# Attention output turned on VectorE straight out of PSUM, and row maxima placed in z's bank

## The chip, the cores and the metric

The kernel runs on one core of a Trainium2 chip. The metric is the device time of one execution in microseconds (us). TensorE (PE) multiplies, VectorE (DVE), ScalarE (ACT) and GpSimd (POOL) do the element-wise work, SyncE (SP) issues most DMAs. Each engine takes its instructions in program order; semaphores hold one engine for another.

## What is computed

Three patch embeddings, one attention layer with residual, one mixture-of-experts layer with residual. Cut to what matters here:

```python
h = concat_i(patches_i(x) @ W_i.T + b_i + pos_i + scale_emb_i)       # (16, 221, 128)
z = layernorm(h)                                                     # z, h per batch: 221 x 128
q, k, v = split(z @ w_qkv.T)                                         # 8 heads of 16
attn = softmax(q @ k.T / sqrt(16))                                   # per head 221 x 221
h = h + (attn @ v) @ w_agg.T + b_agg
y = sum_k w_k * (gelu(layernorm(h)[token] @ w1[e]) @ w2[e])          # 1024 tokens, top 2 of 8 experts
h = h + y
```

## The kernel before

All programs for the engines are written out by hand, one loop over c from -2 to 16 on each. One pass of it is a round. Round c does the attention of batch c, the beginning of batches c+1 and c+2 (turns, projections, statistics) and the end of batch c-1 (product with the probabilities, normalising, output projection, residual). Patch products of the second half of the batch fill TensorE in rounds -2 to 5 after the table PLAN (`tok_some`); rounds 7 to 14 carry the 23 expert tiles, three a round (`zs_turn`, `hidden`, `down`), with n = c - 7. The copy of the expert output out of PSUM, `y_evac(n - 1)`, and the wait of `hidden(n, 1)` for it exist from n = 1 on.

PSUM is short: s_ps has four banks for the scores, m_ps three, e_ps one. In m_ps, bank 0 holds q, then v, then the product with the probabilities; bank 1 holds h, the placed maxima, k, and hidden layers of experts; bank 2 holds z, the turned output and the output projection. Whoever writes a bank waits for its last reader.

TensorE's order in a round: `s1(c, 0)` (scores for the row maxima, query rows 0 to 127), `z_turn(c+1)`, `hidden(n, 0)`, `pv(c-1)` (32 matmuls at L1044), `hidden(n, 1)`, patches, `s1(c, 1)`, `o_turn(c-1)` (four transposes at L1058), `hidden(n, 2)`, `project_q(c+1)` (L962), `h_turn(c+2)`, patches, `place_max(c)` (L1016), `zs_turn(n+1)` (L1083), patches, `s2(c, 0)` (scores again, key by query, minus the maxima, L987 and L1031), `project_k(c+1)` (L972), `on_turn(c-1)` (two transposes at L1064 and L1065), patches, `down(n, 0)`, `s2(c, 1)`, `aggregate(c-1)` (L1069), `down(n, 1)`, `project_v(c+1)`, `down(n, 2)`, patches. `s2(c, 1)` waits for the first two exponentials (probs_ready), since it overwrites their banks.

ScalarE's order: `zT_copy`, gelus, `o_raw_copy` (L517), `q_high`, `h_copy` (L487), in expert rounds a table load, `nmaxT_copy` (L505), two exponentials (L511), `k_high`, `oT_copy` (L521), two exponentials. VectorE's order: two maxima (L739), patch evacuation, `ffn_z`, `y_evac` (L811), two maxima, `norm(c-1)` (L747, L752), `zsT_evac`, `q_low`, statistics, `k_low` (L724), `ln_z`, `v_copy`, `residual(c-1)`.

The output of `pv` has head and channel on partitions and tokens on columns. Before, ScalarE copies it to o_raw, TensorE turns it, VectorE divides by the sums, TensorE turns it back, ScalarE copies it to o_T, which `aggregate` takes.

Of the kernel before, what the change touches and what calls it, by code (L numbers as in the profile page):

```python
# [147 lines left out]
def build(nc, x0, x1, wt, pos, bias, wqkv, wagg, bagg, consts, ew, ei, w1, w2, z0, out):  # L148
    with ExitStack() as ctx:
# [35 lines left out]
        o_raw = sb("o_raw", [P, 2, N])  # L185
        warm = sb("warm", [P, 1])
        rden = sb("rden", [P, 2, HEADS])
        o_sb = sb("o_sb", [P, 2, P])
        o_T = sb("o_T", [P, N])
# [40 lines left out]
        with nc.sbuf_tensor("x_lo0", x_shape(0), F32R) as x_lo0, \  # L230
# [248 lines left out]
        def _(act):  # L479
# [50 lines left out]
            def load_table(func):  # L530
                s.activation(warm[:], c_sb[:, C_SGN:C_SGN + 1], func)  # L531
# [70 lines left out]
        def _(dve):  # L602
            v = nc.vector
            v.memset(m_ps[:], 0.0).then_inc(psum_set, 1)
# [136 lines left out]

            def norm(b):
                dve.wait_ge(o_turned, b + 1)
                for t in range(2):
                    n = TILE_N[t]
                    o = m_ps[0:n, 2, 256 * t:256 * (t + 1)].rearrange("p (h e) -> p h e", e=32)
                    v.reciprocal(rden[0:n, t, :], o[:, :, DH]).then_inc(rden_ready, 1)  # L747
                dve.wait_ge(rden_ready, b * 2 + 2)
                for t in range(2):
                    n = TILE_N[t]  # L750
# [130 lines left out]
        def _(pe):  # L881
# [259 lines left out]
            for c in range(-2, BATCH + 1):  # L1141
# [22 lines left out]
                if behind:  # L1164
                    o_turn(c - 1)
# [111 lines left out]
```

## Time and profile before

| what | value |
|---|---|
| runs | 327.64 us median of 3 (325.01 to 327.82) |
| profiled execution | 327.83 us, its span 326.0 us |
| mean granted TensorE clock | 0.93 |
| busy: PE, DVE, ACT, POOL | 280.6, 179.3, 152.5, 94.0 us |
| instructions: PE, DVE, ACT | 3051, 416, 250 |

The profile is of one execution. Times of a row are its start, counted from the span's start, and its length; the end of a matmul is modelled, so the next one may start before it. What follows "[" is how long the engine was idle before the row, and which engine's instruction released it. The granted clock is 1.00 at 2.4 GHz and 0.50 at 1.2 GHz. The span falls into a prologue (loads and patches of the first eight batches, until about 61 us), the rounds 0 to 15 (until about 303 us), and a tail.

### The profile page before, as it was taken

How to read it: one execution, taken by the hardware profiler on the slowest of the kernel's cores; microseconds unless marked ns; L12 is line 12 of the kernel's file. 1: busy time of each engine (PE TensorE's matmuls, PEld its weight loads, DVE VectorE, ACT ScalarE, POOL GpSimd, SP SyncE). 2: the span in 40 equal slices, each digit the busy share in tenths (PEclk: the TensorE clock that was granted, in tenths of full speed). 3: DMA queues.
4: the chain of work that ended last, by engine and by line, in shares of the span. 5: the costliest groups of instructions: out<-in, count | busy, mean ns of one | idle time of the engine just before them, and what ended most of it. 6: DMA issues, size and time to landing. Idle time of an engine off the chain costs nothing.

```text
span 326.0 us, 7492 instructions
## 1 busy us (share of the span) xinstructions
PE 280.6 (86%) x3051; PEld 228.9 (70%) x3051; DVE 179.3 (55%) x416; ACT 152.5 (47%) x250; POOL 94.0 (29%) x148
## 2 busy tenths in 40 slices
PE   6699999499999999996889898989898989896620
PEld 6588986377777888875678787878787868684310
DVE  2782654837385686776735646454555554534260
ACT  3650502143525436356475756666656665643200
POOL 3000003010264646648122525151515150302000
PEclk9799999699999999999999999999999989987555
DMA  6999019500000001001110101010101000000321
GB/s 203 389 377 338 0 25 349 144 2 2 0 20 14 25 7 31 21 13 42 42 27 24 43 24 41 25 45 16 49 16 43 16 26 14 26 13 21 111 73 43
DMA packets 18356, 22.32 MB, mean 68 GB/s; under 512 B 2331, under 2 KB 14339, under 8 KB 18291
## 3 DMA queue, kind: packets, MB, share of 16 engines
q1 hardware_dynamic: 16563, 19.24, 18.3%
q0 software_dynamic: 1760, 2.60, 2.7%
q8 instruction: 25, 0.41, 0.5%
q14 instruction: 8, 0.07, 0.1%
HBM read 17.42 MB, written 5.95 MB: 72 GB/s over the span
## 4 chain that ended last, share of the span: by engine, by line
PE 71%; DVE 7%; ACT 7%; DMA 7%; issue 3%; POOL 1%; SPq 1%; POOLq 0%; DVEq 0%; ACTq 0%
PE s_ps L901 11%; PE s_ps L987 11%; PE e_ps L901 9%; PE e_ps L1114 7%; PE m_ps L1044 5%; PE m_ps L972 5%; PE m_ps L1100 4%; PE m_ps L962 4%; DVE nmax L739 4%; ACT L531 3%; DMA g_sb<-y_rows 3%; PE s_ps L1031 3%; PE m_ps L1058 2%; PE e_ps L1100 2%; DMA x_raw<-x 2%
## 5 line engine op out<-in xcount | busy, mean ns | idle before, releaser
L739 DVE TENSOR_REDUCE nmax<-s_ps 128x4 fp32r<-128x884 f32 (+1 forms) x64 | 65.9, 1070 | 26.9 <-PE s_ps L987 26.9
L511 ACT ACTIVATE probs<-s_ps 128x888 f32<-128x888 f32 (+1 forms) x64 | 54.7, 905 | 26.5 <-PE s_ps L1031 26.5
L449 POOL DMA_INDIRECT y_rows<-y_sb,idx_u x23 | 22.7, 989 | 65.7 <-DVE y_sb L811 61.2
L724 DVE TENSOR_TENSOR k_lo<-m_ps,k_hi 128x442 fp32r<-128x442 f32 x16 | 9.9, 619 | 40.1 <-ACT k_hi L500 40.1
L409 POOL TENSOR_TENSOR var_eps<-mv,eps_t 128x2 f32<-128x2 f32 x16 | 3.1, 194 | 97.2 <-DVE mv L706 97.1
L1044 PE MATMUL m_ps<-probs,v_aug 93*32 93x221 f32 (+1 forms) x512 | 28.8, 366 | 0.7 <-ACT probs L511 0.7
L1114 PE MATMUL e_ps<-w_sb,hidT 128*128 x184 | 25.4, 283 | 0.0
L438 POOL DMA_INDIRECT z_slots<-z,slot_u x20 | 22.3, 1117 | 6.0 <-issue 4.6
L987 PE MATMUL s_ps<-k_hi,q_a 32*128 32x222 f32 (+1 forms) x256 | 18.8, 312 | 5.8 <-DVE nmax L739 5.4
L1114 PEld LDWEIGHTS e_ps<-w_sb,hidT 128*128 128x128 f32 x184 | 23.2, 198 | 0.1
L1031 PE MATMUL s_ps<-nmaxT,sel_r 32*128 32x222 f32 (+1 forms) x256 | 19.4, 290 | 4.3 <-ACT nmaxT L505 4.2
L987 PE MATMUL s_ps<-q_a,k_hi 32*128 32x222 f32 (+1 forms) x256 | 20.9, 316 | 1.9 <-ACT probs L511 1.9
L1044 PEld LDWEIGHTS m_ps<-probs,v_aug 93*32 93x32 f32 (+1 forms) x512 | 15.6, 113 | 9.0 <-issue 1.0
L987 PEld LDWEIGHTS s_ps<-k_hi,q_a 32*128 32x128 f32 (+1 forms) x256 | 11.9, 172 | 12.7 <-DVE nmax L739 7.8
L531 ACT ACT_TABLE_LOAD x16 | 20.5, 1283 | 0.3
L495 ACT ACTIVATE q_a<-m_ps,c_sb 128x442 fp32r<-128x442 f32 x16 | 10.1, 629 | 22.0 <-PE m_ps L962 22.0
L491 ACT COPY zT<-m_ps 128x221 f32<-128x221 f32 x16 | 5.5, 344 | 31.1 <-PE m_ps L954 31.1
L987 PE MATMUL s_ps<-q_a,k_lo 32*128 32x222 f32 (+1 forms) x256 | 18.4, 276 | 0.0
L972 PE MATMUL m_ps<-zT,wqkv_sb 128*128 128x221 f32 x64 | 17.8, 404 | 0.0
L901 PE MATMUL s_ps<-x_hi,w_hi 128*128 128x248 f32 (+2 forms) x64 | 13.4, 366 | 4.5 <-ACT w_hi L536 4.5
L987 PEld LDWEIGHTS s_ps<-q_a,k_hi 32*128 32x128 f32 (+1 forms) x256 | 11.7, 172 | 7.7 <-issue 3.0
L731 DVE COPY v_aug<-m_ps 128x256 f32<-128x256 f32 x16 | 6.8, 423 | 18.0 <-PE m_ps L979 18.0
(127 smaller groups left out, 624.2 us busy)
## 6 DMA issues: line engine op xcount, KB each, us to landing
x_raw<-x SPq DMA_DIRECT2D x8, 512.0 KB, 9.1
w_raw<-wt SPq DMA_DIRECT2D x6, 512.0 KB, 10.1
w_sb<-w SPq DMA_DIRECT2D x1, 2048.0 KB, 9.6
z_slots<-z SPq DMA_DIRECT2D x1, 1518.0 KB, 9.3
zs<-z_slots SPq DMA_DIRECT2D x7, 198.0 KB, 2.5
out<-h SPq DMA_DIRECT2D x11, 64.0 KB
c_sb<-consts SPq DMA_DIRECT2D x1, 599.0 KB, 10.2
w_raw<-wt SPq DMA_DIRECT2D x2, 256.0 KB, 5.1
```

What stands on the lines that cost most here:

```text
L438: g.indirect_dma_start(z_dram, bass.IndirectOffsetOnAxis(ap=slot_u[0:n, col:col + 1], axis=0), z[0:n, t, k, :], None).then_inc(scattered[b ...
L449: g.indirect_dma_start(y_dram, bass.IndirectOffsetOnAxis(ap=idx_u[:, at:at + 1], axis=0), y_sb[:, i, :], None).then_inc(y_out, 16)
L511: s.activation(probs[0:n, blk, 2 * f:2 * f + 2].rearrange("p t u n -> p t (u n)"), s_ps[0:n, 2 * f:2 * f + 2, 0:2 * NE], ACT.Exp, scale=DH ...
L531: s.activation(warm[:], c_sb[:, C_SGN:C_SGN + 1], func)
L739: v.tensor_reduce(nmax[0:n, blk, 2 * f:2 * f + 2, 0:2], src, AX_X, ALU.max, negate=True).then_inc(max_ready, 1)
L901: mm = pe.matmul(dst, w_part[:, t, :], src, start=(k == 0 and c == 0), stop=(k == 2 and c == PATCHES[scale] - 1))
L972: mm = pe.matmul(m_ps[:, 1, u * N:(u + 1) * N], wqkv_sb[:, 2 + u, :], zT[:], start=True, stop=True)
L987: mm = pe.matmul(dst[0:n, t, u * NE:(u + 1) * NE], a[rs, u, P * blk:P * blk + n], b[rs, u, :], start=start, stop=stop)
L1031: mm = pe.matmul(s_ps[0:n, t, u * NE:(u + 1) * NE], sel_r[rs, u, 0:n], nmaxT[rs, :], start=False, stop=True)
L1044: mm = pe.matmul(bank[32 * t:32 * t + 32, :], v_aug[0:n, b % 2, blk, HALF * r + t, :], probs[0:n, blk, t, r, 0:N], start=(blk == 0), stop= ...
L1100: mm = pe.matmul((e_ps if i % 2 else m_ps[:, 1])[:, c * P:(c + 1) * P], w1_now[:, i, c * P:(c + 1) * P], zsT[:, i, :], start=True, stop=True)
L1114: mm = pe.matmul(e_ps[:, i * P:(i + 1) * P], hidT[:, i, c, :], w2_sb[:, bass.ds(e, 1), c, :].rearrange("p a d -> p (a d)"), start=(c == 0) ...
```

## The change

The output of `pv` is turned in 32x32 blocks by VectorE: `turn(c-1)`, one transpose of 128x448 straight out of bank 0, stands between the two pairs of maxima, behind `ffn_z` and ahead of `y_evac`. `norm` then works on tokens within blocks (14 sums and 14 x 16 values a partition) and turns the result back with a second block transpose of 128x224, into o_T. The weight of the output projection is permuted on the host to match. The six transposes on TensorE and two copies on ScalarE are gone. The maxima are placed in bank 2 instead of 1, so `project_k(c+1)` waits for `h_ready` and moves from behind `s2(c, 0)` to right behind `place_max(c)`; in `s2` all sixteen products now stand ahead of the eight matmuls with the maxima. `project_q` waits for `turn` in place of the copy to o_raw.

```diff
-            def o_raw_copy(b):
-                act.wait_ge(pv_done, b + 1)
-                s.copy(o_raw[:], m_ps[:, 0, 0:2 * N].rearrange("p (r n) -> p r n", r=2)).then_inc(o_raw_ready, 1)
-
-            def oT_copy(b):
-                act.wait_ge(on_turned, b + 1)
-                s.copy(o_T[:], m_ps[:, 2, 0:N]).then_inc(oT_ready, 1)
...
+            def turn(b):
+
+                dve.wait_ge(pv_done, b + 1)
+                v.transpose(o_tok[:].rearrange("p r j i -> p (r j i)"),
+                            m_ps[:, 0, 0:2 * NB * 32]).then_inc(o_tok_ready, 1)
+
             def norm(b):
...
+                dve.wait_ge(o_tok_ready, b + 1)
+                v.reciprocal(rden[:], o_tok[:, :, :, DH]).then_inc(rden_ready, 1)
+                dve.wait_ge(rden_ready, b + 1)
+                v.tensor_tensor(o_sb[:].rearrange("p j r d -> p r j d"), o_tok[:, :, :, 0:DH],
+                                rden[:].unsqueeze(3).to_broadcast([P, 2, NB, DH]), ALU.mult).then_inc(o_ready, 1)
+                dve.wait_ge(o_ready, b + 1)
+                if b:
+                    dve.wait_ge(agg_done, b)
+                v.transpose(o_T[:], o_sb[:].rearrange("p j r d -> p (j r d)")).then_inc(oT_ready, 1)
...
+                if c - 1 >= 0:
+                    turn(c - 1)
                 y_evac(n - 1)
...
                 if b >= 2:
-                    pe.wait_ge(o_raw_ready, b - 1)
+                    pe.wait_ge(o_tok_ready, b - 1)
...
             def project_k(b):
 
-                if b:
-                    pe.wait_ge(nmaxT_ready, b)
+                if b + 1 < BATCH:
+                    pe.wait_ge(h_ready, b + 2)
                 else:
-                    pe.wait_ge(h_ready, 2)
+                    pe.wait_ge(hidT_ready, N_TILES - 1)
...
             def place_max(b):
 
                 pe.wait_ge(max_ready, b * 4 + 4)
-                if b + 2 < BATCH:
-                    pe.wait_ge(h_ready, b + 3)
+                if b + 1 < BATCH:
+                    pe.wait_ge(zT_ready, b + 2)
+                else:
+                    pe.wait_ge(h1_ready, b - 1)
...
+                for u in range(2):
+                    four(s_ps, kh, q, blk, u, u == 0, False)
+                    four(s_ps, kl, q, blk, u, False, False)
+
+            def s2_maxima(b, blk):
                 n = TILE_N[blk]
+                pe.wait_ge(nmaxT_ready, b + 1)
...
-                if behind:
-                    o_turn(c - 1)
                 hidden(n, 2)
...
                     place_max(c)
+                if ahead1:
+                    project_k(c + 1)
                 if n >= 0:
                     zs_turn(n + 1)
...
-                    s2(c, 0)
-                if ahead1:
-                    project_k(c + 1)
-                if behind:
-                    on_turn(c - 1)
+                    s2_products(c, 0)
+                    s2_maxima(c, 0)
```

VectorE in round 11, before, from the first maxima to the copy of zsT:

```order
L739 TENSOR_REDUCE nmax<-s_ps 128x2x2 [waits s1_done]
L739 TENSOR_REDUCE nmax<-s_ps 128x2x2
L811 COPY y_sb<-e_ps 128x384 [waits y_out,y_done]
L739 TENSOR_REDUCE nmax<-s_ps 93x2x2 [waits s1_done]
L739 TENSOR_REDUCE nmax<-s_ps 93x2x2
L747 RECIPROCAL rden<-m_ps 128x8 [waits o_turned]
L747 RECIPROCAL rden<-m_ps 93x8
L752 TENSOR_TENSOR o_sb<-m_ps,rden 128x128 [waits rden_ready]
L752 TENSOR_TENSOR o_sb<-m_ps,rden 93x128
L801 COPY zsT<-e_ps 128x384 [waits zs_turned]
```

The same place in the change:

```order
L730 TENSOR_REDUCE nmax<-s_ps 128x2x2 [waits s1_done]
L730 TENSOR_REDUCE nmax<-s_ps 128x2x2
L736 STREAM_TRANSPOSE o_tok<-m_ps 128x448 [waits pv_done]
L805 COPY y_sb<-e_ps 128x384 [waits y_out,y_done]
L730 TENSOR_REDUCE nmax<-s_ps 93x2x2 [waits s1_done]
L730 TENSOR_REDUCE nmax<-s_ps 93x2x2
L741 RECIPROCAL rden<-o_tok 128x14 [waits o_tok_ready]
L743 TENSOR_TENSOR o_sb<-o_tok,rden 128x2x7x16 [waits rden_ready]
L748 STREAM_TRANSPOSE o_T<-o_sb 128x224 [waits agg_done,o_ready]
L795 COPY zsT<-e_ps 128x384 [waits zs_turned]
```

The copy y_sb now stands behind an instruction that waits for pv_done, and norm's wait for TensorE is gone.

TensorE in round 11, before, from the turn of h (L945) to the first scores with the maxima (L1031):

```order
L945 MATMUL m_ps<-c_sb,hT 128x128 [waits hidT_ready,k_ready,hT_ready]
L946 MATMUL m_ps<-c_sb,hT 93x128
L1016 MATMUL m_ps<-ident_r,nmax 128x128 [waits h_ready,max_ready]
L1016 MATMUL m_ps<-ident_r,nmax 128x94
L1083 MATMUL e_ps<-c_sb,zs 128x128 [waits hidT_ready,zs_in]
L1083 MATMUL e_ps<-c_sb,zs 128x128 x2
L987 MATMUL s_ps<-q_a,k_hi 128x222 x4
L987 MATMUL s_ps<-q_a,k_lo 128x222 x4
L1031 MATMUL s_ps<-nmaxT,sel_r 128x222 [waits nmaxT_ready]
```

TensorE in round 11 of the change, from the turn of h (L941) to the first products of the scores (L983):

```order
L941 MATMUL m_ps<-c_sb,hT 128x128 [waits hidT_ready,k_ready,hT_ready]
L942 MATMUL m_ps<-c_sb,hT 93x128
L1014 MATMUL m_ps<-ident_r,nmax 128x128 [waits zT_ready,max_ready]
L1014 MATMUL m_ps<-ident_r,nmax 128x94
L968 MATMUL m_ps<-zT,wqkv_sb 128x221 [waits h_ready]
L968 MATMUL m_ps<-zT,wqkv_sb 128x221
L1074 MATMUL e_ps<-c_sb,zs 128x128 [waits hidT_ready,zs_in]
L1074 MATMUL e_ps<-c_sb,zs 128x128 x2
L983 MATMUL s_ps<-q_a,k_hi 128x222 [waits max_ready]
```

The two matmuls of `project_k` (L968, L972 before) stand ahead of the scores now, and the wait for h_ready has moved from the placing matmul to them.

## Rows read from the trace of the kernel before

**Rows 1.** The page, parts 1 and 4: busy time; chain that ended last by engine.
```profile
PE 280.6 (86%) x3051; PEld 228.9 (70%) x3051; DVE 179.3 (55%) x416; ACT 152.5 (47%) x250; POOL 94.0 (29%) x148
...
PE 71%; DVE 7%; ACT 7%; DMA 7%; issue 3%; POOL 1%; SPq 1%; POOLq 0%; DVEq 0%; ACTq 0%
```
**Rows 2.** Windows: stretch, its length, busy PE PEld DVE ACT POOL, granted clock, DMA, GB/s.
```profile
130.00:143.00 13.00, 12.99 (x180) 10.88 (x176) 9.22 (x25) 6.20 (x11) 7.67 (x11) 1.00 0.08 21
143.00:156.00 13.00, 9.53 (x139) 7.06 (x131) 9.68 (x24) 6.19 (x11) 8.48 (x14) 1.00 0.10 28
223.00:240.00 17.00, 15.86 (x197) 13.12 (x199) 9.03 (x22) 10.73 (x18) 6.31 (x9) 1.00 0.11 32
266.00:268.00 2.00, 1.42 (x21) 1.12 (x18) 1.45 (x7) 0.90 (x4) 0.36 (x2) 0.74 0.00 0
268.00:270.00 2.00, 2.00 (x8) 1.76 (x8) 0.00 (x0) 1.94 (x4) 1.25 (x2) 0.50 0.03 8
```
**Rows 3.** Timeline of round 11 (experts): start, length, engine, line, what, idle before.
```profile
224.96 1.71 PE L1044 MATMUL m_ps<-probs,v_aug 128*32 128x221 f32 x32
...
226.60 1.16 PE L1100 MATMUL e_ps<-zsT,w_now 128*128 128x128 f32 x8
...
226.73 0.53 ACT L517 COPY o_raw<-m_ps 128x442 f32<-128x442 f32 x1 [0.24 <-PE m_ps L1044]
...
231.64 0.39 PE L1016 MATMUL m_ps<-ident_r,nmax 128*128 128x128 f32 x2 [0.63 <-ACT h_sb L487]
...
231.88 0.53 PE L1083 MATMUL e_ps<-c_sb,zs 128*128 128x128 f32 x3
...
233.30 0.38 PE L1031 MATMUL s_ps<-nmaxT,sel_r 32*128 32x222 f32 x4 [0.48 <-ACT nmaxT L505]
...
234.06 1.71 ACT L511 ACTIVATE probs<-s_ps 128x888 f32<-128x888 f32 x2 [0.81 <-PE s_ps L1031]
...
236.00 0.35 PE L987 MATMUL s_ps<-q_a,k_hi 32*93 32x222 f32 x4
```
**Rows 4.** Groups by line, shapes apart, VectorE: count, busy us, mean ns, idle before.
```profile
L724 DVE TENSOR_TENSOR k_lo<-m_ps,k_hi 128x442 fp32r<-128x442 f32 x16 | 9.9, 619 | 40.1 <-ACT k_hi L500 40.1
...
L811 DVE COPY y_sb<-e_ps 128x384 f32<-128x384 f32 x7 | 3.8, 548 | 0.0
```
**Rows 5.** Timeline of round 5 (patch products).
```profile
133.65 0.66 PE L1058 MATMUL m_ps<-c_sb,o_raw 128*128 128x128 f32 x4
...
133.77 2.06 DVE L739 TENSOR_REDUCE nmax<-s_ps 93x4 fp32r<-93x884 f32 x2 [0.89 <-PE s_ps L987]
...
134.14 0.91 PE L962 MATMUL m_ps<-zT,wqkv_sb 128*128 128x221 f32 x4
...
136.12 0.39 PE L1016 MATMUL m_ps<-ident_r,nmax 128*128 128x128 f32 x2
...
136.97 0.37 PE L987 MATMUL s_ps<-q_a,k_hi 32*128 32x222 f32 x4
...
137.83 1.01 PE L972 MATMUL m_ps<-zT,wqkv_sb 128*128 128x221 f32 x4
...
137.95 1.72 ACT L511 ACTIVATE probs<-s_ps 128x888 f32<-128x888 f32 x2 [1.05 <-PE s_ps L1031]
...
138.68 0.27 PE L1064 MATMUL m_ps<-c_sb,o_sb 128*128 128x128 f32 x1
...
139.81 0.34 PE L987 MATMUL s_ps<-q_a,k_hi 32*93 32x222 f32 x4
```
**Rows 6.** Timelines of rounds 2, 3 and 7, four rows.
```profile
96.58 0.32 PE L1016 MATMUL m_ps<-ident_r,nmax 128*128 128x128 f32 x2
...
107.39 2.05 DVE L739 TENSOR_REDUCE nmax<-s_ps 93x4 fp32r<-93x884 f32 x2
107.51 0.91 PE L962 MATMUL m_ps<-zT,wqkv_sb 128*128 128x221 f32 x4
...
161.77 0.66 PE L1058 MATMUL m_ps<-c_sb,o_raw 128*128 128x128 f32 x4 [0.21 <-ACT o_raw L517]
```

More of the change, by code:

```diff
@@ L23 @@
 NE = N + 1
+NB = -(-N // 32)
 TAPS = sum(PATCHES)
@@ L184, in build @@
         probs = sb("probs", [P, 2, HALF, 2, NE])
[L185 to L189, printed above, removed]
+        warm = {ACT.Exp: sb("warm_exp", [P, 1]), ACT.Gelu: sb("warm_gelu", [P, 1])}
+        o_tok = sb("o_tok", [P, 2, NB, 32])
+        rden = sb("rden", [P, 2, NB])
+        o_sb = sb("o_sb", [P, NB, 2, DH])
+        o_T = sb("o_T", [P, NB * 32])
         h1 = sb("h1", [P, 2, 2, P])
@@ L504, in nmaxT_copy @@
                 act.wait_ge(max_placed, b + 1)
-                s.copy(nmaxT[:], m_ps[:, 1, 0:NE]).then_inc(nmaxT_ready, 1)
+                s.copy(nmaxT[:], m_ps[:, 2, 0:NE]).then_inc(nmaxT_ready, 1)
             def exps(b, blk):
@@ L740, in maxima @@
                                     negate=True).then_inc(max_ready, 1)
+            def turn(b):
+                dve.wait_ge(pv_done, b + 1)
+                v.transpose(o_tok[:].rearrange("p r j i -> p (r j i)"),
+                            m_ps[:, 0, 0:2 * NB * 32]).then_inc(o_tok_ready, 1)
             def norm(b):
[L743 to L750, printed above, removed]
-                    o = m_ps[0:n, 2, 256 * t:256 * (t + 1)].rearrange("p (h e) -> p h e", e=32)
-                    v.tensor_tensor(o_sb[0:n, t, :].rearrange("p (h d) -> p h d", d=DH), o[:, :, 0:DH],
-                                    rden[0:n, t, :].unsqueeze(2).to_broadcast([n, HEADS, DH]),
-                                    ALU.mult).then_inc(o_ready, 1)
+                dve.wait_ge(o_tok_ready, b + 1)
[7 more added lines that the diff above has]
+                v.transpose(o_T[:], o_sb[:].rearrange("p j r d -> p (j r d)")).then_inc(oT_ready, 1)
             def residual(b):
@@ L1031, in s2 @@
                         mm = pe.matmul(s_ps[0:n, t, u * NE:(u + 1) * NE], sel_r[rs, u, 0:n], nmaxT[rs, :],
-                                       start=False, stop=True)
+                                       start=False, stop=(u == 1))
                 mm.then_inc(s2_done, 1)
@@ L1039, in pv @@
                 for r in range(2):
-                    bank = m_ps[:, 0, r * N:(r + 1) * N]
+                    bank = m_ps[:, 0, r * NB * 32:r * NB * 32 + N]
                     for blk in range(2):
@@ L1046, in pv, with aggregate @@
                 mm.then_inc(pv_done, 1)
-            def o_turn(b):
-                pe.wait_ge(o_raw_ready, b + 1)
-                if b + 2 < BATCH:
-                    pe.wait_ge(zT_ready, b + 3)
+            def aggregate(b):
+                pe.wait_ge(oT_ready, b + 1)
+                if b + 1 < BATCH:
+                    pe.wait_ge(nmaxT_ready, b + 2)
                 else:
                     pe.wait_ge(h1_ready, b)
-                for t in range(2):
-                    n = TILE_N[t]
-                    for r in range(2):
-                        mm = pe.transpose(m_ps[0:n, 2, 256 * t + P * r:256 * t + P * (r + 1)],
-                                          o_raw[:, r, P * t:P * t + n], ident)
-                mm.then_inc(o_turned, 1)
-            def on_turn(b):
-                pe.wait_ge(o_ready, b * 2 + 2)
-                pe.transpose(m_ps[:, 2, 0:N0], o_sb[:, 0, :], ident)
-                pe.transpose(m_ps[:, 2, N0:N], o_sb[0:N1, 1, :], ident[0:N1, 0:N1]).then_inc(on_turned, 1)
-            def aggregate(b):
-                pe.wait_ge(oT_ready, b + 1)
                 pe.matmul(m_ps[:, 2, 0:P], o_T[:, 0:N0], wagg_sb[:], start=True, stop=True)
@@ L1188, in _ @@
                 if here:
-                    s2(c, 1)
+                    s2_products(c, 1)
+                    s2_maxima(c, 1)
                 if behind:
@@ L1260 @@
         "wqkv": np.concatenate([twice, qkv[:, 2].reshape(P, 1, P)], axis=1),
-        "wagg": a["L0_attn_w_agg"].T,
+        "wagg": a["L0_attn_w_agg"].T.reshape(2, HALF, DH, P).transpose(1, 0, 2, 3).reshape(P, P),
         "bagg": np.broadcast_to(a["L0_attn_b_agg"][None, :], (P, P)),
```

24 lines of the change are left out of this document (9 added, 15 removed).

## Prediction

> **What bounds the kernel now.** I read the page first. TensorE is busy for 86% of the span and carries 71% of the chain that ended last [rows 1], so the first guess is that whatever leaves TensorE leaves the time. The windows then show that this is true of some stretches and not of others [rows 2]: in a round with patch products TensorE is busy 12.99 of 13.00 us, in a round with experts 15.86 of 17.00 us. "Round" is one pass of the loop over c below; rounds 0 to 5 carry patch products, 8 to 14 the experts with the copy y_sb ahead of the second hidden layer, 7 begins the experts, 6 and 15 carry neither.
>
> So the timelines of one round of each kind decide. In the expert round [rows 3] the reader is to see three joints. TensorE goes from the product with the probabilities (224.96, 1.71 long) straight into the second hidden layer (226.60), because VectorE copied y_sb meanwhile (0.55 [rows 4]). Later it idles 0.63 for h_sb, and 0.48 for nmaxT, which stands behind a table load on ScalarE. And between the first exponential (234.06, two of 1.71 in all) and the second block's scores (236.00) there are 1.94 us, of which ScalarE needs 1.71. In the patch round [rows 5] the last joint is as tight: exponentials at 137.95, ending at 139.66, and the scores that overwrite their bank at 139.81. TensorE is filled up to that joint by project_k (137.83), the turn back of the normalised output (138.68) and seven patches. That cover is what the change takes away.
>
> **What goes.** On TensorE, six transposes a batch: the four of o_raw hold the queue for 0.49 us (133.65 to 134.14 [rows 5]); the two of o_sb would by half of that take 0.25, and the first of them shows 0.27 in all (138.68); they overlap what follows, and I take 0.2. Together some 0.7 us a batch, 11 us over 16. On ScalarE, the copies o_raw (0.53 at 226.73 [rows 3]) and o_T: ScalarE waits for TensorE after them anyway, so I price them at nothing beyond what follows. Also gone is the 0.48 us wait for nmaxT in the expert rounds, since all sixteen products now stand ahead of it.
>
> **What comes, and where.** VectorE gets one 128x448 transpose out of PSUM between the two pairs of maxima (turn), and in norm a reciprocal, a product and a 128x224 transpose in place of four instructions. No row shows a VectorE transpose. The nearest rows are other instructions with PSUM input [rows 4]: 0.55 us for 384 columns, 0.62 for 442. I take 0.65, six columns more than the second. Below, nothing shorter than the 384-column copy speaks for it (0.55); above, twice 0.62 (1.25), if four-byte elements pass in two goes. The Trainium skill, "VectorE: DVE Perf Modes", section "The three transpose paths", gives 311 ns for a 128x128 bf16 block transpose; if that grew in proportion to the columns, 448 would cost about 1.09 us by estimate, and each expert round 0.44 more. No trace here shows which. The three instructions of norm cost at most 0.62 each by the same rows. They stand where the old norm stood, no longer wait for TensorE, and their product is used only after the second block's scores, so I cost them at nothing; if q_low behind them is late by 1 us, project_v still has over 2 us.
>
> **Expert rounds, step by step (round 11 [rows 3]).** turn waits for the last product with the probabilities, ending at 226.67, and starts like the o_raw copy, at 226.73. It ends at 227.38. The copy y_sb now stands behind it in VectorE's queue: 227.93. The second hidden layer waits for y_sb: 228.00 in place of 226.60, a new TensorE stall of 1.40. The four transposes are gone, so from the third hidden layer on the shift is 1.40 - 0.49 = 0.91. h_sb, for which place_max waited until 231.64, is late by as much. project_k now stands ahead of the scores and waits for it in place_max's stead (the bank is the same): it starts at 231.64 + 0.91 = 232.55, and holds TensorE 0.85 (137.83 to 138.68 [rows 5]): 233.40. The turns of zs (231.88) show 0.53, of which the next matmuls cover the end; I take 0.46: 233.86. nmaxT, for which TensorE waited until 233.30, is there at 234.21, before the products end. The whole block takes 0.86 (136.97 to 137.83 [rows 5]): 234.72. The exponentials start 0.12 later, 234.84, against 234.06: +0.78. They end at 236.55, so the second block starts at 236.65, against 236.00: +0.65. Behind it nothing was waiting but TensorE itself (the rest of the round is its own queue), so the next round begins 0.65 later. Seven such rounds: +4.55 us.
>
> **Patch rounds (round 5 [rows 5]).** Without the 0.49, TensorE would reach place_max at 135.63, but VectorE's maxima end only at 133.77 + 2.06 = 135.83: place_max at 135.89, a gain of 0.23 and not 0.49. Now project_k (0.85) stands between it and the scores: exponentials at 137.95 - 0.23 + 0.85 = 138.57, ending at 140.28; second block at 140.38 against 139.81: +0.57, with TensorE idle there about 0.9 us. I take +0.55 for rounds 0, 1, 4 and 5. In round 2 place_max (96.58 [rows 6]) is preceded by patches of twice the columns, so TensorE and not VectorE comes last there: all of the 0.49 counts, and longer patches behind the first block hide most of the rest: 0. In round 3 VectorE is the late one: its second maxima began at 107.39 [rows 6], only when a hT evacuation and ffn_z were through. turn comes right there: 107.39 + 0.65 = 108.04, and project_q, which now waits for turn, moves from 107.51 to 108.1, +0.6. With project_k ahead of the scores +1.45 at the exponentials, +1.35 for the round. Sum of the patch rounds: 4 x 0.55 + 0 + 1.35 = +3.55.
>
> **The rest.** Round 6 ends in the wait for zs from DRAM, whose chain leaves VectorE ahead of turn: 0. In round 7 the first two hidden layers stand behind the scores and no y_sb is copied; the four transposes waited 0.21 for ScalarE's o_raw (161.77 [rows 6]), so 0.70 goes at once, and some of the nmaxT wait: -0.9. Round 15 and the tail: turn costs 0.3 on VectorE, the transposes go, the last rows are DMAs that wait for the store of batch 14: 0. Sum: 4.55 + 3.55 - 0.9 = +7.2 us. The profiled execution took 327.83 us around its span of 326.0; 335.0, or 334.8 against the median of 327.64.
>
> **Rivals.**
> 1. TensorE's saving comes through and the joints give way (faster). It needs the exponentials not to be the gate behind the first block. For it: the 86% and the 71% [rows 1], and expert rounds where project_k falls into the old wait for h_sb. Price: 15 x 0.7 plus seven waits of 0.48, some 13.9 us: 314; with half of it, 321. It decides from the point where patches or down products fill 1.8 us behind the first block without project_k; the patch round has only seven patches, 1.0 us, so I hold it unlikely.
> 2. The moves cancel: the stall of 1.40 in the experts is eaten up by the 0.49, the h_sb wait of 0.63 and the nmaxT wait of 0.48, and the patch rounds are even because turn never shows. Time 326 to 330.
> 3. The clock. In round 13 the windows show a granted clock of 0.74 from 266 to 268 us and 0.50, the level of 1.2 GHz, from 268 to 270 [rows 2], after short idle stretches like those of the round above. That is 2 x 0.26 + 2 x 0.50 = 1.5 us of full-speed work lost at most, an estimate. The change puts a new idle of 1.4 us into each expert round and one of about 0.9 behind each first block. If three expert rounds more paid 1.5 it is +4.5 on top, 339.5; if five did, 342.5. Against it: from 143 to 156 us TensorE was busy 9.53 of 13.00 us only and kept a granted clock of 1.00 [rows 2].
> 4. The transpose costs 1.25 and not 0.65: 0.6 more in seven expert rounds and round 3, with little elsewhere: +4.8, 339.6.
>
> **Chances.** Main forecast 0.46 (its own range 332 to 337.5), rival 1 0.12, rival 2 0.19, rival 3 0.13, rival 4 0.10. A measurement of this kernel can tell about 1%, 3.3 us, from no change. All but 0.01 of the main case and both slower rivals lie beyond that: slower 0.68; same is rival 2 and that 0.01: 0.20; faster 0.12. The range of 8 in 10 leaves most of rival 1 out below and the worst of rival 3 above: 324.5 to 341.5.
>
> **What would show it right or wrong.** In the changed profile: the second hidden layer starts about 1.4 us after the product with the probabilities ends, with y_sb named as releaser; a VectorE transpose of 128x448 near 0.65 us; the second block's scores waiting about 0.5 to 0.9 us for probs in every round; an expert round longer by 0.65 us and a patch round by 0.55; no TensorE wait for nmaxT. Wrong if the second hidden layer follows the product with the probabilities with no wait, if the gap from the exponentials' start to the second block stays covered by TensorE's own work, or if the granted clock drops in more rounds than before.

## The result, and the profile after

| what | before | after |
|---|---|---|
| runs, median | 327.65 us (325.01 to 327.82, 4 runs) | 331.53 us (330.28 to 331.76, 4 runs) |
| ratio | | 1.013, 95% interval 1.0072 to 1.0187 (of the two medians alone 1.012) |
| profiled execution, span | 327.83, 326.0 us | 331.72, 329.9 us |
| mean granted clock | 0.93 | 0.93 |

The kernel became slower, by 3.9 us of the 7.2 that the forecast had summed up. It named the side and both mechanisms; the size was too large. Times of runs below are medians; one of the four runs of the kernel of experiment 3 took 503.84 us, 185 more than the longest of the other three, and is left out there.

The page after, its parts 1 and 4, which answer to [rows 1]:

```profile
PE 270.2 (82%) x2955; PEld 218.5 (66%) x2955; DVE 195.9 (59%) x416; ACT 140.0 (42%) x218; POOL 95.3 (29%) x148
...
PE 64%; DVE 11%; ACT 9%; DMA 6%; issue 4%; POOL 1%; SPq 1%; POOLq 0%; DVEq 0%; ACTq 0%
```

TensorE lost 10.4 us of busy time and 96 instructions, about the 11 us that the forecast took off it, and ScalarE 12.5 us. The chain says where that went: TensorE's share of it fell from 71% to 64%, and VectorE and ScalarE together took 6 points more. Work left the engine that was called the bound, and the time went up.

The waits of TensorE name the new joints (columns: who waits, for whom; us in total, times, longest):

```profile
PE s_ps L983 <- ACT probs L514: 9.7, 15, 1.8
PE e_ps L1091 <- DVE y_sb L805: 9.1, 7, 1.3
...
PE m_ps L958 <- DVE o_tok L736: 2.5, 3, 1.1
PE m_ps L968 <- ACT h_sb L490: 1.8, 7, 0.4
```

The first two rows are the two stalls forecast: the second block's scores wait for the exponentials in 15 rounds, the second hidden layer for the copy y_sb in seven. Those for nmaxT are gone. The wait for the exponentials is not the same everywhere: the traces show 0.48 us in rounds 1 and 2, about 0.8 in rounds 3 to 5, 1.81 in round 6, none in round 7 and only 0.24 to 0.28 in the expert rounds 8 to 13. The forecast had 0.5 to 0.9 "in every round"; this sign came true in the patch rounds alone.

Round 11 after, which answers to [rows 3] (start, length, engine, line, what, idle before):

```profile
230.17 1.71 PE L1049 MATMUL m_ps<-probs,v_aug 128*32 128x221 f32 x32
231.94 0.65 DVE L736 STREAM_TRANSPOSE o_tok<-m_ps 128x448 f32<-128x448 f32 x1 [0.85 <-PE m_ps L1049]
232.51 0.52 DVE L805 COPY y_sb<-e_ps 128x384 f32<-128x384 f32 x1
233.18 1.13 PE L1091 MATMUL e_ps<-zsT,w_now 128*128 128x128 f32 x8 [1.31 <-DVE y_sb L805]
...
237.72 1.01 PE L968 MATMUL m_ps<-zT,wqkv_sb 128*128 128x221 f32 x4 [0.23 <-ACT h_sb L490]
...
241.76 0.35 PE L983 MATMUL s_ps<-q_a,k_hi 32*93 32x222 f32 x4 [0.24 <-ACT probs L514]
```

The product with the probabilities starts 5.21 us later than in the trace before. With these 5.21 us taken off, the rows stand beside the forecast so: turn 226.73 (forecast 226.73), second hidden layer 227.97 (228.00), project_k 232.51 (232.55), second block 236.55 (236.65). Before, the second block stood at 236.00: +0.55 up to there. The round as a whole grew by 0.41, since round 11 of before was 0.13 longer than its neighbours; for these, 0.53 is the mean.

The patch round's joint in round 5, which answers to [rows 5], has the gap of about 0.9 as 0.82:

```profile
138.14 0.98 PE L968 MATMUL m_ps<-zT,wqkv_sb 128*128 128x221 f32 x4
...
140.49 1.71 ACT L514 ACTIVATE probs<-s_ps 128x888 f32<-128x888 f32 x2 [1.79 <-PE s_ps L1036]
142.25 0.35 PE L983 MATMUL s_ps<-q_a,k_hi 32*93 32x222 f32 x4 [0.82 <-ACT probs L514]
```

The groups of VectorE's instructions give what no trace had shown (count, busy us, mean ns, idle before), beside [rows 4]:

```profile
L736 DVE STREAM_TRANSPOSE o_tok<-m_ps 128x448 f32<-128x448 f32 x16 | 10.4, 647 | 10.5 <-PE m_ps L1049 10.5
L743 DVE TENSOR_TENSOR o_sb<-o_tok,rden 128x224 f32<-128x224 f32 x16 | 7.9, 492 | 0.5
L748 DVE STREAM_TRANSPOSE o_T<-o_sb 128x224 f32<-128x224 f32 x16 | 6.6, 411 | 0.5
L805 DVE COPY y_sb<-e_ps 128x384 f32<-128x384 f32 x7 | 3.6, 520 | 0.0
L741 DVE RECIPROCAL rden<-o_tok 128x14 f32<-128x14 f32 x16 | 3.6, 225 | 0.0
```

The length of a round is read from the start of ScalarE's copy zT to the next one. Two of the 16 such rows of the trace after:

```profile
229.35 0.34 ACT L494 COPY zT<-m_ps 128x221 f32<-128x221 f32 x1 [2.13 <-PE m_ps L950]
246.52 0.34 ACT L494 COPY zT<-m_ps 128x221 f32<-128x221 f32 x1 [2.14 <-PE m_ps L950]
```

So round 11 lasts 17.17 us. The rounds of both kernels, and those quoted for the experiments, are read like this (in us; an asterisk where the granted clock falls inside the round; the fall in the tail, which both kernels have, is not marked):

| round | before | after | forecast of the difference |
|---|---|---|---|
| 1 | 14.63 | 15.18 | +0.55 |
| 2 | 14.56 | 14.51 | 0 |
| 3 | 12.92 | 14.34 | +1.35 |
| 4, 5 | 13.09, 13.02 | 13.51, 13.48 | +0.55 each |
| 6 | 13.46 | 14.55* | 0 |
| 7 | 17.14 | 17.17* | -0.9 |
| 8 to 12 | 16.64, 16.61, 16.64, 16.76, 16.62 | 17.18, four times 17.17 | +0.65 each |
| 13 | 18.22* | 17.18 | +0.65 |
| 14 to the end of the span | 50.25* | 49.04 | +0.65 |

Every row without an asterisk on either side comes within 0.25 us of its forecast. Every asterisk is a fall of the clock, and these stand in other rounds after than before. The windows after, over the border of rounds 6 and 7 (stretch, its length, busy PE PEld DVE ACT POOL, granted clock, DMA, GB/s); the kernel before has two falls, of which [rows 2] shows one:

```profile
154.00:156.00 2.00, 0.85 (x25) 0.71 (x25) 0.45 (x1) 1.52 (x3) 1.91 (x5) 1.00 0.02 3
156.00:158.00 2.00, 1.34 (x12) 0.99 (x8) 1.75 (x5) 1.71 (x2) 1.65 (x3) 0.68 0.42 101
158.00:160.00 2.00, 1.96 (x19) 1.44 (x20) 0.39 (x2) 0.00 (x0) 0.00 (x0) 0.50 0.15 42
160.00:162.00 2.00, 2.00 (x22) 1.07 (x22) 1.88 (x2) 1.32 (x2) 0.00 (x0) 0.50 0.08 23
162.00:164.00 2.00, 2.00 (x32) 0.95 (x28) 0.94 (x4) 0.51 (x2) 0.00 (x0) 0.61 0.07 7
```

So two questions went to the chip. Are the two joints what costs, each by itself? And what part have the falls of the clock in a difference of 3.9 us?

### The profile page after: what moved, and what is told of

Same layout as the page of the kernel before. It is cut to its first block, busy times and chain, and to the rows that moved or that the text cites. A ratio compares the mean times of both kernels' runs of the same rounds, so it can differ in the third digit from the quotient of the medians.

```text
span 329.9 us, 7285 instructions
## 1 busy us (share of the span) xinstructions
PE 270.2 (82%) x2955; PEld 218.5 (66%) x2955; DVE 195.9 (59%) x416; ACT 140.0 (42%) x218; POOL 95.3 (29%) x148
## 4 chain that ended last, share of the span: by engine, by line
PE 64%; DVE 11%; ACT 9%; DMA 6%; issue 4%; POOL 1%; SPq 1%; POOLq 0%; DVEq 0%; ACTq 0%
PE s_ps L983 11%; PE s_ps L897 11%; ACT probs L514 7%; PE e_ps L897 7%; PE m_ps L1049 6%; DVE nmax L730 5%; PE m_ps L1091 5%; PE e_ps L1105 4%; PE m_ps L968 4%; PE m_ps L958 3%; DMA g_sb<-y_rows 3%; PE e_ps L1091 3%; PE s_ps L1036 2%; DMA x_raw<-x 2%; PE m_ps L1060 2%
## 5 line engine op out<-in xcount | busy, mean ns | idle before, releaser
L1049 PE MATMUL m_ps<-probs,v_aug 93*32 93x221 f32 (+1 forms) x512 | 30.2, 380 | 0.7 <-ACT probs L514 0.7
L983 PE MATMUL s_ps<-q_a,k_hi 32*128 32x222 f32 (+1 forms) x256 | 19.2, 318 | 9.7 <-ACT probs L514 9.7
L1105 PEld LDWEIGHTS e_ps<-w_sb,hidT 128*128 128x128 f32 x184 | 22.4, 191 | 4.5 <-issue 4.5
L983 PE MATMUL s_ps<-k_hi,q_a 32*128 32x222 f32 (+1 forms) x256 | 19.0, 315 | 5.6 <-DVE nmax L730 5.2
L983 PEld LDWEIGHTS s_ps<-q_a,k_hi 32*128 32x128 f32 (+1 forms) x256 | 11.9, 176 | 16.8 <-ACT probs L514 13.5
L983 PEld LDWEIGHTS s_ps<-k_hi,q_a 32*128 32x128 f32 (+1 forms) x256 | 12.1, 174 | 12.9 <-DVE nmax L730 7.1
L958 PE MATMUL m_ps<-zT,wqkv_sb 128*128 128x221 f32 x64 | 16.3, 378 | 2.5 <-DVE o_tok L736 2.5
L968 PE MATMUL m_ps<-zT,wqkv_sb 128*128 128x221 f32 x64 | 15.8, 370 | 1.8 <-ACT h_sb L490 1.8
L463 POOL COPY w_now<-w_sb 128x512 f32 x23 | 14.7, 657 | 8.2 <-PE m_ps L1091 7.9
L1091 PE MATMUL m_ps<-zsT,w_now 128*128 128x128 f32 x120 | 16.8, 283 | 0.0
L736 DVE STREAM_TRANSPOSE o_tok<-m_ps 128x448 f32<-128x448 f32 x16 | 10.4, 647 | 10.5 <-PE m_ps L1049 10.5
```

The source lines that it names most:

```text
L958: mm = pe.matmul(m_ps[:, 0, u * N:(u + 1) * N], wqkv_sb[:, u, :], zT[:], start=True, stop=True)
L968: mm = pe.matmul(m_ps[:, 1, u * N:(u + 1) * N], wqkv_sb[:, 2 + u, :], zT[:], start=True, stop=True)
L983: mm = pe.matmul(dst[0:n, t, u * NE:(u + 1) * NE], a[rs, u, P * blk:P * blk + n], b[rs, u, :], start=start, stop=stop)
L1049: mm = pe.matmul(bank[32 * t:32 * t + 32, :], v_aug[0:n, b % 2, blk, HALF * r + t, :], probs[0:n, blk, t, r, 0:N], start=(blk == 0), stop= ...
L1091: mm = pe.matmul((e_ps if i % 2 else m_ps[:, 1])[:, c * P:(c + 1) * P], w1_now[:, i, c * P:(c + 1) * P], zsT[:, i, :], start=True, stop=True)
L1105: mm = pe.matmul(e_ps[:, i * P:(i + 1) * P], hidT[:, i, c, :], w2_sb[:, bass.ds(e, 1), c, :].rearrange("p a d -> p (a d)"), start=(c == 0) ...
```

## The experiments

Four kernels come first, which undo one move each or both, then four that price single costs, then the two kernels profiled again. The kernel before ran beside them: 327.24 us with the first four, 328.23 with the second four, 327.61 with the last three.

**1. The turn behind y_sb.** In the edits here and below, "..." stands for lines in between that are not printed.

```diff
+                y_evac(n - 1)
                 if c - 1 >= 0:
                     turn(c - 1)
-                y_evac(n - 1)
```

> The change with turn moved behind the copy y_sb on VectorE, still ahead of the second maxima; nothing else. If the stall of the second hidden layer is VectorE's order (y_sb queued behind an instruction that waits for the product with the probabilities), the wait of 9.1 us in total on y_sb goes to about 0, each of the rounds 8 to 14 gets shorter by the 1.31 us of that wait (an expert round 17.17 -> about 15.9 us), rounds 0 to 7 stay, and the time is 331.5 - 7 x 1.3 = about 322.4 us. If it is VectorE's added time between the maxima as such, wherever it stands, the round stays near 17.2 us and the time within 1.5 us of 331.5.

Measured: 320.36 us (319.14 to 321.75), ratio 0.979 (0.972 to 0.986). The expert rounds last 15.83 us in place of 17.17. In round 11 of this kernel the copy runs beside the product with the probabilities, and TensorE has no wait for it:

```profile
226.00 1.71 PE L1049 MATMUL m_ps<-probs,v_aug 128*32 128x221 f32 x32
226.84 0.55 DVE L805 COPY y_sb<-e_ps 128x384 f32<-128x384 f32 x1
...
227.64 1.16 PE L1091 MATMUL e_ps<-zsT,w_now 128*128 128x128 f32 x8
227.78 0.65 DVE L736 STREAM_TRANSPOSE o_tok<-m_ps 128x448 f32<-128x448 f32 x1 [0.39 <-PE m_ps L1049]
```

The whole stall of 1.31 comes back as time (1.34 a round). Seven rounds make 9.4 of the 11.2 us between the medians; the profile also has no fall of the clock in rounds 6 and 7, which is 2.3 us there, and its round 1 begins 2.3 us later. One line of order, on an engine that is busy 59% of the span, turns a kernel 1.3% slower than before into one 2.1% faster (interval 1.4 to 2.8%).

**2. project_k back behind the first block.**

```diff
                 if here:
                     place_max(c)
-                if ahead1:
-                    project_k(c + 1)
...
                     s2_maxima(c, 0)
+                if ahead1:
+                    project_k(c + 1)
```

> The change with project_k put back behind the first block of scores. If project_k was the cover of the exponentials, patch rounds 1 to 5 get shorter by 0.65 to 0.9 us each and round 0 by about 0.3, round 6 by about 1; expert rounds stay within 0.1 us (there the wait for nmaxT takes the place of project_k, and project_k the place of the wait for the exponentials): 331.5 - 5 = about 326.5 us. The wait for probs at the scores falls from 9.7 us to under 3, that for nmaxT comes back with about 4 us. If the granted clock of rounds 13 and 14 hangs on short idles, it may fall again, for 1 to 3 us more. The rival, that the place of project_k does not matter and the 0.5 us of a patch round is VectorE's lateness, says 331.5 within 1 us.

Measured: 325.41 us (323.39 to 327.9), ratio 0.9945 (0.9899 to 0.9991). Rounds 1 to 5 last 14.62, 13.95, 13.57, 12.74 and 12.74: 3.40 us less than in the changed kernel. The expert rounds stay at 17.17. Round 6, expected 1 us shorter, is not: 13.45, as in a profile of the changed kernel without a fall there (13.42, experiment 10). The missing fall in rounds 6 and 7 is 2.3 us of the 6.1 between the medians. TensorE's waits there changed places:

```profile
PE e_ps L1091 <- DVE y_sb L805: 9.1, 7, 1.3
PE s_ps L1036 <- ACT nmaxT L508: 7.2, 8, 1.1
...
PE s_ps L983 <- ACT probs L514: 2.7, 2, 1.8
```

The wait for probs falls from 9.7 to 2.7, the one for nmaxT is back with 7.2 (expected about 4). In expert rounds project_k only fills the time in which TensorE would wait for nmaxT; in patch rounds, where patches fill everything, its early place costs 0.56 to 0.77 of its 0.85 us.

**3. Both moves undone.** The two edits above together.

> Both moves: turn behind y_sb, project_k behind the first block. The two costs are in different rounds, so they should add: 331.5 - 9.1 - 5 = about 317.5 us, expert rounds about 15.9, patch rounds 4 and 5 about 12.7 us. If both moves only shift which wait comes last, the second adds less than half of what it does alone: above 320.

Measured: 315.88 us (315.21 to 318.39, 3 runs), ratio 0.969 (0.959 to 0.980). Expert rounds 15.83, rounds 1 to 5 as in experiment 2. In the rounds the two costs add up: they lie in different ones. The medians fall by 15.7 us and not by 11.2 and 6.1 together; the profiles of 1 and of 2 both lack the fall of the clock in rounds 6 and 7, and that gain comes only once.

**4. The turn behind y_sb, project_k late in the patch rounds alone.** As 1, and:

```diff
-                if ahead1:
+                if ahead1 and c >= E0:
                     project_k(c + 1)
...
+                if ahead1 and c < E0:
+                    project_k(c + 1)
```

> As the run with both moves, but project_k stays ahead of the first block in rounds 7 to 14 and goes behind it in rounds -1 to 6 only. In the expert rounds its place should be nearly even (it fills the wait for nmaxT or the wait for the exponentials): within 1 us of the run with both moves, about 317.5 us. If the idle of the nmaxT wait is what lets the granted clock fall in rounds 13 and 14, this version keeps the clock there and is 1 to 3 us faster than the run with both moves.

Measured: 316.13 us (314.91 to 317.28), ratio 0.966 (0.959 to 0.973). Rounds as in 3 within 0.2 us. This and 3 can't be told apart, and neither has a fall of the clock within rounds 1 to 14, so the question whether the wait for nmaxT brings falls isn't answered by them; both beat the kernel before by 3 to 3.4%. With the order put right, the transposes on VectorE are worth some 11 us between the medians. About 3 of these are the two falls that the profiles of the kernel before have in its rounds 12 to 14 and those of 3 and 4 have not. The places of the turn and of project_k had taken all of it away, and more.

**5. Round 6 filled.** Matmuls of zeros, whose result nothing uses, in the idle pieces of round 6.

```diff
-KEEP = {}
+KEEP = {6: (0, 0, 6, 8)}
```

> The changed kernel with some more filler matmuls of zeros in round 6, whose result nothing uses. In the profile of the changed kernel the granted clock is 0.50 to 0.68 over 156 to 164 us, right behind the idle pieces of round 6 (0.82 us ahead of its first layer, 1.81 us ahead of its second), and rounds 6 and 7 last 14.55 and 17.17 us against 13.33 and 15.99 in the experiment with the turn behind y_sb, whose program is the same there and whose clock stays at 1.00. Theory (the fall of the clock follows that idle time and comes in most executions): the clock stays at 1.00 there, the two rounds go to about 13.4 and 16.0 us, time 329.3 us. Rival (the fall comes in some executions only, whatever the program does): time 331.5 us within 1 us, and the profile can show either.

Measured: 330.92 us (328.31 to 332.27, 10 runs), ratio 1.009 (1.006 to 1.013), not to be told from the changed kernel's. In the profile the clock stays at 1.00, but rounds 6 and 7 last 14.90 and 15.97, not 13.4 and 16.0. The turn of zs starts at 159.25, where it stood at 158.04:

```profile
155.15 0.39 SPq L353 DMA_DIRECT2D zs<-z_slots  x1
156.74 1.95 PE L920 MATMUL e_ps<-zero 128*128 128x128 f32 x16
159.25 0.55 PE L1074 MATMUL e_ps<-c_sb,zs 128*128 128x128 f32 x3 [0.56 <-DMA zs<-z_slots]
```

The filler is through at 158.69, and TensorE waits another 0.56 for zs. That transfer was issued 9.24 us into the round, as in the other profiles of this order, and was there 4.1 us later and not 2.6 to 2.7. So a late transfer, and not the length of the filler, made this round long; why it was late no run shows. The number alone fits the rival (331.5 within 1), the clock alone fits the theory, and by itself the experiment decides nothing, since experiment 10 has no fall there either, without filler.

**6. The turn first in the patch rounds.** On top of 4:

```diff
                     maxima(c, 0)
+                if 0 <= c - 1 and c < E0:
+                    turn(c - 1)
                 if (c - 1, 1) in UNIT_ENDS:
...
-                if c - 1 >= 0:
+                if c >= E0:
                     turn(c - 1)
```

> As the fastest version so far (turn behind y_sb, project_k early in the expert rounds only; 316.1 us), and in the patch rounds the turn stands ahead of hT's and the second layer's VectorE work. Theory (in patch rounds VectorE's turn holds back the first layer's matmul by the wait on o_tok, 2.5 us over three rounds): this wait goes, the sum is 1 us less, 315.1 us. Rival (what comes later in those rounds, the exps, sets their length): 316.1 us within 0.7 us. If the second layer's work is what is late, rounds 0 to 5 get 0.5 us longer each and the time is 319 us.

Measured: 317.74 us (317.53 to 318.75), ratio 0.970 (0.967 to 0.973). The wait on o_tok is gone (it was 2.5 us, 3 times), rounds 1 and 3 are 0.53 and 0.28 shorter than in 4, but rounds 4 and 5 are 0.37 and 0.39 longer. There the turn of z now waits for the second layer's VectorE work:

```profile
127.22 0.30 PE L951 MATMUL m_ps<-c_sb,z_sb 128*128 128x128 f32 x1 [0.33 <-DVE h1k L759]
```

In round 6, 1.2 us longer, the wait for zs from DRAM grew from 1.6 to 2.4 us: zs is read back after the second layer's work on VectorE, and its transfer is now issued 10.4 us into the round and not 9.25. The clock fell there too, and round 7 is 1.3 us longer. So the sum is 1.6 us more and not 1.0 less, between the theory and the third case: a miss. What stands first on VectorE makes the other late.

**7. The turn executed twice.** The second transpose, with the semaphore, writes to a tile that nothing reads (the text below says it of the first).

```diff
                 if c - 1 >= 0:
                     turn(c - 1)
+                    v.transpose(o_tok2[:].rearrange("p r j i -> p (r j i)"),
+                                m_ps[:, 0, 0:2 * NB * 32]).then_inc(o_tok_ready, 1)
```

> The changed kernel with the 128 x 448 transpose out of PSUM executed twice (the first result isn't used). The trace has 647 ns for one. Theory (the transpose is paid in full where y_sb stands behind it and matmuls wait for y_sb, in the seven expert rounds, and in rounds 3 and 6, and is hidden elsewhere): nine times 0.65, +5.8 us, 337.4 us, and TensorE's wait on y_sb goes from 1.3 to 1.95 us. Rival (VectorE's time between the maxima is on the path everywhere): sixteen times 0.65, +10.4 us, 342 us. Rival (it is hidden, the wait on y_sb ends with something else): under +1.5 us.

Measured: 340.92 us (340.29 to 344.04), ratio 1.043 (1.037 to 1.048): +9.4 over the changed kernel where the theory had +5.8. Rounds 10 to 12 last 17.70, or 0.53 more, and the wait on y_sb goes from 1.31 to 1.83. Against the theory, rounds 1 and 2, where it had the turn hidden, are 0.53 and 0.24 longer too, and round 3 by 0.50. VectorE's timeline in round 10 shows why it is 0.53 and not 0.65: each instruction starts before the row of the one ahead has ended.

```profile
218.80 0.65 DVE L737 STREAM_TRANSPOSE o_tok<-m_ps 128x448 f32<-128x448 f32 x1 [0.85 <-PE m_ps L1052]
219.38 0.61 DVE L845 STREAM_TRANSPOSE o_tok<-m_ps 128x448 f32<-128x448 f32 x1
219.91 0.52 DVE L806 COPY y_sb<-e_ps 128x384 f32<-128x384 f32 x1
```

Rounds 8, 9 and 13 last 19.2. They hold most of the missing time, and the windows of round 8 (columns as above) say what it is:

```profile
180.00:182.00 2.00, 0.35 (x8) 0.00 (x0) 1.58 (x3) 0.17 (x1) 0.00 (x0) 1.00 0.00 0
182.00:184.00 2.00, 1.81 (x16) 1.62 (x20) 0.04 (x1) 0.28 (x1) 1.35 (x2) 0.70 0.00 0
184.00:186.00 2.00, 2.00 (x22) 1.78 (x17) 1.28 (x2) 0.32 (x1) 1.69 (x3) 0.50 0.19 66
186.00:188.00 2.00, 1.93 (x12) 1.43 (x10) 1.76 (x4) 1.30 (x3) 1.13 (x2) 0.95 0.10 33
```

TensorE does nearly nothing for 2 us (0.35 of 2.00), the clock goes to 0.50 behind it, and the round is 1.5 us longer than its neighbours with the same program: three times in these rounds, 4.5 us, and the clock falls twice more over rounds 6 and 7. So a single stall can have two prices: its length, and in some rounds a fall of the clock behind it. Rounds 10 to 12 have the same stalls and no fall.

**8. The turn behind the maxima.** On top of 4, moved from ahead of `maxima(c, 1)` to ahead of `norm`.

```diff
-                if c - 1 >= 0:
-                    turn(c - 1)
                 if 0 <= c < BATCH:
                     maxima(c, 1)
...
                 if c - 1 >= 0:
+                    turn(c - 1)
                     norm(c - 1)
```

> As the fastest version so far (316.1 us), but the turn out of PSUM stands behind the second maxima, where the norm stands, not between the two maxima. Theory (the place between the maxima is needed because m_ps comes free only by the turn, and the next projection into that bank waits for it): a wait of TensorE on m_ps's release of 1.5 to 2.5 us in each round, +25 us, 341 us. Rival (the bank is not wanted so soon): 316.1 us within 1.5 us.

Measured: 360.32 us (356.11 to 360.39), ratio 1.094 (1.087 to 1.102), +44 over kernel 4. TensorE's waits:

```profile
PE m_ps L957 <- DVE o_tok L736: 30.3, 13, 3.1
```

2.3 us a round, within the 1.5 to 2.5 expected, in 13 rounds: 30 us where the forecast was +25. The rest, 14 us, is about what ten falls of the clock at 1.5 us would give, which is an estimate: rounds 8 and 10 last 17.78 and 17.79, rounds 9 and 11 19.31 with a fall in each, and there are ten falls over the rounds 1 to 14. The place between the maxima is needed; only its order against y_sb was wrong.

**9 to 11. The two kernels again, unchanged.** What one profile can't tell is whether a fall belongs to the program or to the execution.

> The kernel before, unchanged, profiled once more. In its first profile the granted clock fell to 0.50 in round 13 (266 to 270 us) and again in round 14, some 1.5 us each. Theory (the program's idle pieces bring the clock near its fall, and in which round it falls changes from execution to execution): falls in other rounds or another number of them, all rounds else within 0.05 us of the first profile. Rival (the falls belong to the program): the same two rounds.

> The changed kernel, unchanged, profiled once more. In its first profile the clock fell between 156 and 164 us, over the border of rounds 6 and 7, which lasted 14.55 and 17.17 us. Theory (which round it falls in changes between executions): rounds 6 and 7 may last 13.4 and 16.0 us and another round may be 1.5 us longer. Rival (it belongs to the program): the fall is there again, with the same lengths within 0.1 us.

> The changed kernel, unchanged, a third profile, for the same question: with the theory, the falls of the clock in the three profiles stand in different rounds; with the rival, all three have it at 156 to 164 us and nowhere else in the rounds 0 to 14.

Measured: 328.30, 329.50 and 330.64 us. The kernel before falls in rounds 12 and 14 this time (18.23 us in round 12, 16.61 in round 13), not 13 and 14:

```profile
250.00:252.00 2.00, 1.52 (x27) 1.08 (x25) 1.80 (x7) 0.99 (x4) 0.00 (x0) 0.85 0.03 4
252.00:254.00 2.00, 2.00 (x7) 1.76 (x8) 0.05 (x1) 1.95 (x3) 1.78 (x4) 0.50 0.25 63
```

The changed kernel has no fall at all in the second profile (rounds 6 and 7: 13.42 and 15.98), and the same one as first in the third (14.57 and 17.16). Here is the second profile over the same stretch of the program, which stands 0.12 us later in it, beside the windows of 154 to 160 us above:

```profile
154.12:156.12 2.00, 0.87 (x25) 0.73 (x25) 0.47 (x1) 1.50 (x3) 1.91 (x5) 1.00 0.02 3
156.12:158.12 2.00, 1.14 (x11) 0.92 (x10) 1.77 (x5) 1.71 (x2) 1.61 (x3) 1.00 0.41 101
158.12:160.12 2.00, 2.00 (x34) 1.40 (x38) 1.18 (x3) 0.47 (x2) 0.00 (x0) 1.00 0.19 48
```

In the stretch ahead of the fall TensorE is as busy in the one as in the other (0.87 against 0.85 of 2.00 us), and only the first lets the clock go. In the second row the first profile shows more busy time, 1.34 against 1.14, with the clock already down within it. So the idle time ahead of a fall doesn't decide alone.

All other rounds from 1 to 13 agree with the first profile of the same kernel within 0.03 us. Neither side is right alone: the same program falls in some executions and not in others, but where it falls it is at one of few places, and the rival's fixed place holds for two profiles of three of the changed kernel and for round 14 of the kernel before.

Falls to 0.50 within rounds 1 to 14, one number a profile (most last 3.4 us, those over the border of rounds 6 and 7 in the changed kernel 6.9 us): before 2 and 2; after 1, 0 and 1; experiments 1 to 6: 0, 1, 0, 0, 0, 1; the turn twice 5; the turn behind the maxima 10.

## Why the prediction was right, and where its sizes were off

**Expert rounds.** The mechanism is right, step by step, as shown for round 11. Forecast +0.65 each, found 0.53 on average against undisturbed rounds of before (17.17 to 16.64 or so). Several terms were a few hundredths too large. I counted the turn with its row of 0.65, but the next instruction starts 0.57 after it (232.51 against 231.94), and a second one adds 0.53 to a round; the turns of zs held TensorE for 0.42 and not 0.46; and the second block starts 1.76 behind the start of the exponentials (240.00 and 241.76), not 1.81. One sign failed: the second block waits only 0.24 to 0.28 for probs in these rounds, not 0.5 to 0.9, since the first down products fill 1.15 us of that time. The mechanism is shown by experiment 1 (undone, -1.34) and by 7 (made longer, +0.53).

**The transpose's price.** 647 ns against the 0.65 taken from the rows of copies. The upper bound of 1.25, and with it rival 4, is out, and so is my estimate of 1.09 us, for which I let the bf16 figure of the Trainium skill ("VectorE: DVE Perf Modes", section "The three transpose paths") grow in proportion to the columns. The measured rows decide: 411 ns for 224 columns and 647 for 448. Twice the columns take 1.57 times as long, so the time doesn't grow in proportion; the shorter one reads SBUF and the longer one PSUM, so what part of it is fixed isn't shown.

**norm at nothing.** Borne out, though no run tests it alone: its three instructions take 225, 492 and 411 ns, and experiments 3 and 4, which keep them, are as fast as the kernel before or faster in all of the rounds 1 to 13 but 3.

**Patch rounds.** Right. Round 6, forecast at 0, is 13.42 without a fall, against 13.46: the wait for probs of 1.81 us there comes out of the wait for zs. Rounds 1 to 5 are forecast at +3.00 and found at +2.80 (0.55, -0.05, 1.42, 0.42, 0.46). Experiment 2 shows that project_k's place makes it: without it rounds 1, 2, 4 and 5 are at or under the kernel before. What is left is round 3, 13.57 against 12.92: the turn ahead of project_q. In experiment 2 it starts 3.54 us into the round and not 2.89, 0.65 later where I had 0.6, and waits for the turn:

```profile
107.53 0.98 PE L958 MATMUL m_ps<-zT,wqkv_sb 128*128 128x221 f32 x4 [1.09 <-DVE o_tok L736]
```

**Round 7** was forecast at -0.9; an undisturbed one gives 15.98 to 17.14, -1.16.

**Where 3 us went.** Without any fall of the clock in rounds 1 to 14 and without the prologue, the rounds sum to about +5.2 where the forecast had +7.2. These 2 us are sizes: 0.8 in the expert rounds, 0.55 in round 0, which is not counted here, 0.3 in round 7, 0.2 in the patch rounds. Most of the rest comes from what the sum left out, the clock. I held falls for a rival that could only add, "if three expert rounds more paid 1.5", and took those in the profile of before as if they stood in the profile after too. They don't: rounds 12 to 14 of before had two in each of two profiles, about 3 us together, and these rounds have none in three profiles of the changed kernel, in spite of its longer idle piece (experiment 2, with the same stalls there, has one in round 14). It pays instead in rounds 6 and 7, 14.55 + 17.17 against 13.42 + 15.98, 2.3 us, in two profiles of three.

Made up from all five profiles: rounds 1 to 5 +2.8; 6 and 7 -1.2, and +1.5 for two falls of three profiles; 8 to 13 +3.1, less the fall of 1.6 that each profile of before has there; round 14 and the tail -1.0, the other fall of before being in it; round 0 and the prologue -1.2. Sum +2.5, and the mean profiled executions stand at 330.6 and 328.1 us. The medians, +3.9, rest on other executions, whose falls nobody counted. So the largest single step at fault in the size is the one that put the clock at nothing in the sum. In these profiles it gave back about 1.6 us net (-3.1 and +1.5); that the remainder of -1.2 ahead of round 1 belongs to the change is not shown.

**Round 0**, forecast at +0.55, can't be read well. From its copy zT to that of round 1 it lasts 18.30, 18.80 and 18.44 us in the three profiles after and 18.04 and 18.44 before, +0.3 on average with a scatter of 0.4 to 0.5, and the granted clock is down to 0.50 in a part of it in all five. The copy zT that begins round 1 stands at 75.09, 75.21 and 73.95 us after, 75.44 and 76.43 before, but also at 77.39 in experiment 1 and 74.89 in 5, whose programs are the same up to there. The -1.2 is no effect that was shown.

**The rivals.** Rival 1, TensorE's saving coming through, was false for this order and true for another: experiments 3 and 4 gave 315.9 and 316.1 us, inside the 314 to 321 that it had. About 3 us of that gain is the clock; the rounds and the tail without falls give some 8 us, or 319, still inside. The stall for y_sb is the largest part of the 15 us between, 9.4 us over seven rounds; project_k in the patch rounds is 3.4, and the fall of the clock in rounds 6 and 7 another 2.3. Rival 2, moves that cancel, is out by the rounds, since both joints cost in full there; by time alone it is close, with 326 to 330 us against 330.28 for the shortest of the four runs. Rival 3 had the right price, 1.5 us a fall (18.22 to 16.61, 19.2 to 17.70, 19.31 to 17.78), and the wrong sign here: there are fewer falls after than before.

## What to carry to other kernels

Before an instruction that waits is put into an engine's queue, look at what is queued behind it and who waits for that: the engine's busy share says nothing of that, and one line of order was worth 11 us here, 9.4 of them in the seven rounds of the stall. When work goes from the busiest engine, check each joint where that work covered another engine's latency; an early place for a projection was free where TensorE would have waited anyway, and cost most of its length where TensorE was filled. For differences of 1%, count the falls of the clock in two or three profiles of both kernels and compare undisturbed rounds; they agreed within 0.03 us here while executions of one kernel differed by 2 us.

## What was not expected of the hardware

- A block transpose of 128x448 four-byte elements out of PSUM takes 647 ns on VectorE, hardly more than a two-input product of 442 columns [rows 4]; 128x224 within SBUF takes 411. Two in a row out of PSUM start 0.58 us apart.
- The same program's granted clock falls in one execution and not in another: rounds 6 and 7 took 31.72, 29.40 and 31.73 us in three profiles. A fall cost about 1.5 us within one expert round.
- More idle time of TensorE went with more falls at the far end (5 with the turn twice, 10 with 30 us of waits for o_tok), but not in between: the changed kernel with its 9.1 us for y_sb has fewer than the kernel before, and experiment 4 kept its clock through a wait of 1.6 us in round 6. Two profiles of the changed kernel are as busy as each other ahead of the place where one falls. What decides between the two at a given place stays open, and no run here settled it.
